# Three graph convolutions: place reads split one and three a step, index copies merged, the affine of the second layer on VectorE, powers consumed two steps later

### Which function is being tuned?

```python
def conv(h, l):                      # 50000 nodes, 128 features
    x_i = h[dst]; x_j = h[src]       # dst is sorted
    m = mlp(concatenate([x_i, x_j - x_i]), phi[l])
    agg = segment_sum(m, dst) / deg
    return mlp(agg, psi[l])
h = relu(conv(x, 0)) + (x @ proj_w + proj_b)
h = relu(conv(h, 1)) + h
x1 = layernorm(x + conv(h, 2))
# nodes without edges need only a gate, layer norm, affine, PReLU and another layer norm of their own row:
rst = layernorm(gate * skip + (1 - gate) * rst) * gamma + beta
x2 = layernorm(x1 + where(rst > 0, rst, prelu * rst))
```

### Which lines change?

The place reads are split 1 + 3 instead of 2 + 2. The first layer's three index copies a step become one copy from an array that is put together beforehand. The second layer's affine runs on VectorE, the third's stays on GpSimd. One power a step becomes one of 128 x 4 a step in the third layer alone and one of 128 x 8 every second step in the lane, both of them used two steps after they were written. The residual sum of the third layer moves to an earlier point of VectorE's step, the first half of ScalarE's part of the first lane norm moves to the second place, and lane stages and stores get one or two steps more lag.

```diff
-FETCHED = TILES // 2
+FIRST_FETCHED = 1
# places(): after src_place
+for n, index in enumerate((e.src, e.dst)):
+    dve.tensor_copy(e.first_index[:, :, n * TILES:(n + 1) * TILES], by_group(index))
+dve.tensor_copy(e.first_index[:, :, 2 * TILES:], by_group(e.src_place)[:, :, 0:FIRST_FETCHED])
# conv_pass()
-    fetch_from = 0 if first_layer else FETCHED
+    fetch_from, FETCHED = (0, FIRST_FETCHED) if first_layer else (FIRST_FETCHED, TILES - FIRST_FETCHED)
# GpSimd
                     if first_layer:
-                        stage_place(g, s)
-                        pool.tensor_copy(at_own[s][:, :], e.dst[:, cols])
-                        pool.tensor_copy(at_src[s][:, :], e.src[:, cols]).then_inc(S["staged"], 1)
+                        pool.tensor_copy(at_first[s][:, :], e.first_index[:, bass.ds(g, 1), :].rearrange("p o k -> p (o k)"))\
+                            .then_inc(S["staged"], 1)
...
-                    if not first_layer and (not isinstance(i, int) or i >= 4):
-                        wait_alone(pool, S["passed"], S["spread"], i - 3)
-                        pool.tensor_tensor(root[u % 2][:, :, :], spread[u % 2][:, :, :], power[:, :, :], ALU.pow)\
-                            .then_inc(S["root"], 1)
+                    g = live(i, 9)
+                    if g is not None and last_layer:
+                        s = (u - 9) % 4
+                        wait_alone(pool, S["passed"], S["spread"], g + 1)
+                        pool.tensor_tensor(root[s][:, :], spread[s][:, :], power[:, 0, :], ALU.pow).then_inc(S["root"], 1)
+                    m = lane(11, 3)
+                    if m is not None and not first_layer:
+                        s = ((u - 11) % 4) // 2
+                        wait_alone(pool, S["passed"], T["spread"], m + 1)
+                        pool.tensor_tensor(n_root[s][:, :, :], n_spread[s][:, :, :], power[:, :, :], ALU.pow)\
+                            .then_inc(T["root"], 1)
...
-                    m = lane(13)
-                    if m is not None and not first_layer:
+                    m = lane(14)
+                    if m is not None and last_layer:
                         affine(pool, T, c, m, n_normed, n_gam, n_aff[s])
# VectorE: after own_done(g = i), ahead of lane(5) and of the scan of total; it stood in lane_gate
+                    g = live(i, 4)
+                    if g is not None and last_layer:
+                        dve.wait_ge(S["x_in"][s], landed(g, s, 4, 16))
+                        dve.wait_ge(S["h_turned"], g + 1)
+                        dve.tensor_tensor(res[s][:, :], b_rows[:, :], x_rows[s][:, :], ALU.add).then_inc(S["residual"], 1)
# VectorE: lane_gate()
-                    if isinstance(i, int) and i == 0: ...
-                    else:
-                        wait_alone(dve, S["passed"], S["root"], i)
-                    g = live(i, 5)
+                    g = live(i, 6)
                     if g is not None and last_layer:
+                        wait_alone(dve, S["passed"], S["root"], g + 1)
                         layernorm_factors(...)
...
+                    m = lane(10)
+                    if m is not None and not last_layer:
+                        affine(dve, T, c, m, n_normed, n_gam, n_aff[s])
...
+                    for lag, n, read, norm_ in ((8, "1", "normed", ln1), (14, "2", "x2_rows", ln2)):
+                        m = lane(lag)
+                        if m is not None:
+                            wait_from(dve, T["root"], lane(8, 3) + 1)
+                            layernorm_factors(...)   # lags were 7 and 13, ahead of the stats
```

More of the change, by code:

```diff
@@ L91, in lane_of, with lane @@
     def lane_of(i):
-        def lane(lag):
+        def lane(lag, more=0):
             m = i - lag
-            return m // 2 if m % 2 == 0 and 0 <= m // 2 < LANE_GROUPS else None
+            return m // 2 if m % 2 == 0 and 0 <= m // 2 < LANE_GROUPS + more else None
         return lane
@@ L100, in run_lane_steps, with lane @@
         for s in range(slots):
-            def lane(lag, s=s):
+            def lane(lag, more=0, s=s):
                 return None if (s - lag) % 2 else k * (slots // 2) + (s - lag) // 2
@@ L126, in tiles, with by_group @@
     return ap.rearrange("p (j f) -> p j f", j=TILES)
+def by_group(index):
+    return index[:, :].rearrange("p (g j) -> p g j", j=TILES)
 def over_features(ap, width):
@@ L194, in build @@
             sb(f"e_{n}", [P, COLS], I32) for n in ("src", "dst", "src_place", "out_row"))
+        e.first_index = sb("e_first_index", [P, GROUPS, 2 * TILES + FIRST_FETCHED], I32)
         e.w2, e.dinv2, e.dinv3, e.out2, e.y1_scale, e.z_scale, e.is_end, e.is_start = (
@@ L651, in _ @@
                 link(dve.tensor_scalar(high[:, :], before[:, :], -float(HALF_COLS), None, ALU.add))
-                dve.scalar_tensor_tensor(e.src_place[:, :], scaled[:, :], float(COLS), src_high[:, :], ALU.mult, ALU.add)
+                link(dve.scalar_tensor_tensor(e.src_place[:, :], scaled[:, :], float(COLS), src_high[:, :], ALU.mult, ALU.add))
+                for n, index in enumerate((e.src, e.dst)):
+                    dve.tensor_copy(e.first_index[:, :, n * TILES:(n + 1) * TILES], by_group(index))
+                dve.tensor_copy(e.first_index[:, :, 2 * TILES:], by_group(e.src_place)[:, :, 0:FIRST_FETCHED])
                 for b in range(BATCHES):
@@ L677, in _ @@
             def _(sp):
-                sp.wait_ge(S["chain"], 11)
+                sp.wait_ge(S["chain"], 12)
                 sp.dma_start(t.place.rearrange("(p c) k -> p c k", p=P), place[:, :, :]).then_inc(S["stored"], 16)
@@ L837, in conv_pass @@
                                  "shift1 normed scaled_gamma affine positive negative residual stats2 moments2 scale2 shift2 "
-                                 "x2_rows", slots="rows_in again_in stored")
+                                 "x2_rows spread root", slots="rows_in again_in stored")
         def sb(name, shape, dt=F32, slots=2):
@@ L849, in conv_pass @@
         mask = sb("mask", [P, GROUP], BF16, 4)
-        at_src, at_own = sb("at_src", [P, TILES], I32, 8), sb("at_own", [P, TILES], I32, 8)
-        at_place, place = sb("at_place", [P, FETCHED], I32, 8), sb("place", [P, FETCHED, 2], F32, 4)
+        at_first = sb("at_first", [P, 2 * TILES + FIRST_FETCHED], I32, 8)
+        at_src, at_place = sb("at_src", [P, TILES], I32, 8), sb("at_place", [P, FETCHED], I32, 8)
+        place = sb("place", [P, FETCHED, 2], F32, 4)
         srcT, phi0, phi1, psi0, psi1, total, mean, convT = (
@@ L865, in conv_pass @@
                 sb(n, [P, GROUP]) for n in "n_rows n_again n_mixed n_aff n_neg n_res n_x2".split())
-            spread, root = sb("spread", [P, 3, TILES]), sb("root", [P, 3, TILES])
-            power = sb("power", [P, 3, TILES], slots=1)[0]
+            spread, root = sb("spread", [P, TILES], slots=4), sb("root", [P, TILES], slots=4)
+            n_spread, n_root = sb("n_spread", [P, 2, TILES]), sb("n_root", [P, 2, TILES])
+            power = sb("power", [P, 2, TILES], slots=1)[0]
         def norm(name):
@@ L911, in step @@
                         sp.dma_start(tiles(n_rows[s][:, :]), node_rows(t.x1, NODE0, lane_base + m)).then_inc(T["rows_in"][s], 16)
-                    m = lane(12)
+                    m = lane(13)
                     if m is not None and not first_layer:
-                        s = ((u - 12) % 4) // 2
+                        s = ((u - 13) % 4) // 2
                         wait_alone(sp, S["passed"], T["residual"], m - 1)
@@ L921, in step @@
                         sp.dma_start(columns_of(out_columns, at(g)), hT[s][:, :]).then_inc(S["columns_out"][s], 16)
-                    g = live(i, 9 if last_layer else 7)
+                    g = live(i, 10 if last_layer else 7)
                     if g is not None:
-                        s = (u - 9 if last_layer else u - 7) % 4
+                        s = (u - 10 if last_layer else u - 7) % 4
                         wait_alone(sp, S["passed"], S["rows"], g + 1)
@@ L935, in step @@
                         sp.dma_start(node_rows(t.x1, NODE0, g), tiles(n_x1[s][:, :])).then_inc(T["x1_out"][s], 16)
-                    m = lane(16)
+                    m = lane(18)
                     if m is not None and not first_layer:
-                        s = ((u - 16) % 4) // 2
+                        s = ((u - 18) % 4) // 2
                         wait_alone(sp, S["passed"], T["x2_rows"], m + 1)
                         sp.dma_start(node_rows(t.x2s, NODE0, lane_base + m), tiles(n_x2[s][:, :])).then_inc(T["stored"][s], 16)
-                run_lane_steps(sp, step, 4, 20, 15)
+                run_lane_steps(sp, step, 4, 20, 17)
                 for s in range(4):
@@ L957, in _ @@
                     for s in range(2):
-                        pool.memset(spread[s][:, :, :], 1.0)
+                        pool.memset(n_spread[s][:, :, :], 1.0)
                     pool.memset(power[:, :, :], -0.5).then_inc(S["filled"], 1)
```

(110 more changed lines are left out.)

### What did one profiled run look like?

The page is one execution under the profiler, slowest core; times in us unless marked ns, Lnnn a source line. Parts: engine busy times, 40 slices in busy tenths (PEclk is TensorE's granted clock), DMA queues, the critical chain, the costliest instruction groups (busy, mean ns, idle before and its releaser), DMA issues. The chain is left out here.

```text
span 9243.3 us, 141006 instructions
## 1 busy us (share of the span) xinstructions
PE 7533.0 (81%) x25143; PEld 3832.3 (41%) x25143; DVE 6350.5 (69%) x19105; ACT 4186.0 (45%) x8728; POOL 6066.7 (66%) x6527
## 2 busy tenths in 40 slices
PE   4788888788887888886899999979987779975554
PEld 1344444344443433333566666644432225532222
DVE  7334334355555677776899999978888879875555
ACT  0455555355555565556344444445543335530000
POOL 0677777688887665655555555558865556667777
PEclk8899999899998999998667776769975559975555
DMA  1577776444444444443222222238777768863332
GB/s 26 162 218 218 217 218 213 136 143 144 146 145 129 124 129 129 133 128 110 73 74 74 75 77 74 74 101 231 231 197 185 185 181 272 271 196 104 104 105 83
DMA packets 1346913, 1349.53 MB, mean 146 GB/s; under 512 B 310215, under 2 KB 958020, under 8 KB 1346764
## 3 DMA queue, kind: packets, MB, share of 16 engines
q1 hardware_dynamic: 1203420, 1110.74, 39.3%
q0 software_dynamic: 137984, 235.27, 10.8%
q10 hardware_dynamic: 5360, 1.99, 0.1%
HBM read 828.51 MB, written 528.35 MB: 147 GB/s over the span
## 5 line engine op out<-in xcount | busy, mean ns | idle before, releaser
L980 POOL DMA_INDIRECT conv_src_rows<-t_h,conv_at_src x784 | 819.0, 1045 | 233.0 <-issue 196.7
L1008 POOL TENSOR_TENSOR conv_root<-conv_spread,conv_power 128x12 f32<-128x12 f32 x218 | 543.5, 2493 | 492.0 <-DVE conv_spread L554 462.2
L1713 ACT ACTIVATE gcn_y<-bank 64x512 f32<-64x512 f32 (+1 forms) x392 | 233.0, 594 | 1364.1 <-PE bank L1650 1364.1
L1212 ACT ACTIVATE conv_phi<-bank,phi_b 128x512 f32<-128x512 f32 x588 | 404.3, 688 | 810.0 <-PE bank L1088 810.0
L1072 PE MATMUL bank<-conv_mean,psi_w 128*128 128x512 f32 x1176 | 585.3, 622 | 124.0 <-ACT conv_convT L1258 124.0
L1087 PE MATMUL bank<-conv_srcT,w_src 128*128 128x512 f32 x1176 | 643.2, 630 | 13.9 <-issue 8.7
L1635 PE MATMUL bank<-ident,gcn_summed 128*128 128x128 f32 (+1 forms) x1568 | 339.1, 357 | 353.6 <-DVE gcn_summed L1755 344.6
L1088 PE MATMUL bank<-conv_ownT,w_own 128*128 128x512 f32 x1176 | 618.6, 608 | 0.0
L1317 DVE SCALAR_TENSOR_TENSOR conv_hT<-bank,proj_b,conv_convT 128x512 f32<-128x512 f32 x98 | 73.6, 751 | 759.6 <-ACT conv_convT L1258 759.6
L1650 PE MATMUL bank<-gcn_degree,l_row 1*64 1x512 f32 (+1 forms) x784 | 589.1, 840 | 0.0
L1649 PE MATMUL bank<-gcn_agg,gcn_w 128*128 128x512 f32 (+2 forms) x784 | 579.7, 831 | 0.0
(11 more groups left out here) (340 smaller groups left out, 20081.9 us busy)
## 6 DMA issues: line engine op xcount, KB each, us to landing
conv_inv<-inv_count SPq DMA_DIRECT2D x294, 256.0 KB
t_h<-conv_rows SPq DMA_DIRECT2D x196, 256.0 KB
t_h<-conv_n_h SPq DMA_DIRECT2D x196, 256.0 KB, 2.9
gcn_mask<-same_next SPq DMA_DIRECT2D x392, 128.0 KB
gcn_res_rows<-t_x SPq DMA_DIRECT2D x196, 256.0 KB
conv_mask<-same_prev SPq DMA_DIRECT2D x196, 128.0 KB
conv_n_columns<-x_columns SPq DMA_DIRECT2D x98, 256.0 KB, 6.0
conv_n_rows<-x SPq DMA_DIRECT2D x98, 256.0 KB, 6.1
```

The costliest lines, as they stand in the source:

```text
L980: pool.indirect_dma_start(rows_[:, j * D:(j + 1) * D], None, table[:, :], bass.IndirectOffsetOnAxis(ap=index[:, j:j + 1], axis=0))\
L1008: pool.tensor_tensor(root[u % 2][:, :, :], spread[u % 2][:, :, :], power[:, :, :], ALU.pow)\
```

### What were the times without the change?

| what | value |
|---|---|
| median of three runs | 9241.79 us |
| profiled execution: its own time, its span | 9244.96 us, 9243.3 us |
| busy share of the span: PE, DVE, ACT, POOL | 81%, 69%, 45%, 66% |
| first layer, 500 to 1500 us | 72 steps |
| second layer, 1750 to 2650 us | 71 steps |
| third layer, 3100 to 4150 us | 74 steps |

### Faster or slower?

The edit saved 5.6% of the run time.

The kernel takes 8730.28 us (median of four runs, 8722.15 to 8734.5); before, 9247.09 us beside it. The ratio is 0.9439, 95% interval 0.9422 to 0.9455: 517 us less.

| stage | before us | after us | difference |
|---|---|---|---|
| ahead of layer one | 266.0 | 263.3 | -2.7 |
| layer one | 1396.7 | 1225.9 | -170.8 |
| layer two | 1313.8 | 1160.3 | -153.5 |
| layer three | 1426.5 | 1123.0 | -303.5 |
| attention pass (unchanged code) | 1759.4 | 1863.6 | +104.2 |

A forecast was written before the change was run, and what follows sets the result against it. GpSimd was taken to bound layers one and two, and TensorE's wait for the residual sum to hold layer three. 9242 - 140 - 115 - 225 + 15 = 8777 us; predicted 8780 us, range 8700 to 8930.

The forecast's parts named there:

- GpSimd bounds it and passes below TensorE: First layer: GpSimd needs some 2.1 us less a step, TensorE becomes the limit; 13.87 to 12.45 us a step, 140 us gained.
- GpSimd is full and is relieved by 1.5 us a step; TensorE takes over: Second layer: GpSimd needs some 1.5 us less, TensorE limits; 12.68 to 11.5 us a step, 115 us gained.
- TensorE waits for the residual sum, which stands behind the wait for the power: Third layer: 2.57 us wait a step; sum moved earlier and powers used later give 11.9 of 14.2 us, 225 us gained.
- TensorE's floor: Layers one and two: TensorE, busy 12.3 and 11.2 us a step, becomes the limit; steps taken as 12.45 and 11.5 us.
- longer tails and unrolled steps give back about 15 us: Cost term for the whole kernel: longer tails and unrolled steps add about 15 us to the time.
- The way to end slower: Layers two and three: reordered waits chain VectorE, ScalarE and GpSimd, some 2.5 us more a step, 9590 us; slower 0.03.

### Why the prediction came out, and which of its terms did not

The total was forecast at 8780 us (8700 to 8930) and measured at 8730. That it lies so close is in part luck, a sum of errors of opposite sign: the three layers' gains were forecast at 480 us and measured at 628, and a loss of 104 us in the attention pass was not forecast.

**Main cause.** In each layer TensorE waited for something else: 113.7 us in 1000 for gathered rows, 99.8 us in 900 for ScalarE behind GpSimd's affine, 190.5 us in 1050 for VectorE's residual sum. The change takes nearly all of these waits away: TensorE, busy 89%, 89% and 82% in the three layers' middles, is busy 100%, 97% and 99.8% of them. That is worth 628 us; the attention pass gives 104 back, and 517 us are left.

**Layer one: "GpSimd bounds it and passes below TensorE".** Right, but only just below, by some 0.1 us of a 12.0 us step (estimated from the run with the place reads split two and two again). Gain 171 us, forecast 140. In that run the layer took 1322.1 us for 1225.9, so the moved read is worth 96 of the 171. The other 75 us go with the merged index copy, one of 0.51 us (0.19 in that run) for three of 0.48, 0.48 and 0.40, which was not run alone.

**Layer two: "GpSimd is full and is relieved by 1.5 us a step; TensorE takes over".** The relief is right: the step went from 12.7 to 11.1 us. Gain 153.5 us, forecast 115. With the affine back on GpSimd the layer took 1310.6 us, +150, so without that move nearly nothing would be left of the gain. TensorE took over only almost: it is busy 97%, and GpSimd has no gap but its own issue and copies. With one place read less the layer took 1125.7 us, 35 less, and TensorE was busy all of 850 us. The read moved from layer one to layer two thus nets some 62 us.

**Layer three: "TensorE waits for the residual sum, which stands behind the wait for the power".** Right on the sum and its wait; gain 303.5 us, forecast 225. The wait for the power stands ahead of the sum in the program, but VectorE never idled in it: its long wait ahead of the sum was 181.9 us in 1050, for the step's last matmul. With the sum moved alone, and a power of 128 x 12 still in each step, the layer took 1126.3 us, within 4 us of the full change. With the sum put back alone in the kernel after it took 1316.2. What held TensorE was the place of one 0.69 us addition in VectorE's order: behind the scan that waits for the same step's last matmul, the mean and the factors. Those 1316.2 us are still 110 below the 1426.5 of before, so the other edits of this layer do shorten the way to a late sum; which of them does was not run alone, and once the sum is early they bring 3 us.

**The term that was mis-sized: TensorE's floor.** The forecast put the steps at 12.45, 11.5 and 11.9 us, each a little above TensorE's busy time per step, which is 12.3, 11.2 and 11.6 us. Measured steps are 12.0, 11.1 and 10.8 us, so the three gains came out 31, 39 and 79 us larger. Two things make busy time too large a floor. The matmuls behind a wait ran longer: in the third layer 681 and 634 ns against 592, at a mean granted clock of 0.95; this alone is 4 x (88 + 42) + 4 x 48 ns = 0.7 us a step there. The clock itself shows behind one wait in the kernel before:

```profile
3410.61 1.11 PE L579 MATMUL bank<-ident,conv_convT 128*128 128x128 f32 x4 [3.52 <-DVE conv_res L1399]
3411.51 1.06 PE L1087 MATMUL bank<-conv_srcT,w_src 128*128 128x512 f32 x1
...
3411.00:3412.00 1.00, 1.00 (x5) 0.85 (x4) 0.84 (x7) 0.00 (x0) 0.00 (x0) 0.50 0.15 47
```

Behind a wait of 3.52 us the granted clock is 0.50, the lower of the two levels (1.2 GHz), and a matmul lasts 1.06 us for 0.59. The second thing: a matmul is recorded as longer than the time to the start of the next (the profile models the ends), so each gap's tail counts as busy. TensorE's timeline in the kernel after:

```profile
3000.44 1.02 PE L1107 MATMUL bank<-conv_ownT,w_own 128*128 128x512 f32 x2
3001.30 1.02 PE L1106 MATMUL bank<-conv_srcT,w_src 128*128 128x512 f32 x2
3002.16 1.02 PE L1107 MATMUL bank<-conv_ownT,w_own 128*128 128x512 f32 x2
```

A pair starts every 0.86 us, 0.43 us a matmul, and one lasts 0.59. The Trainium skill, TensorE: Matmul & The Clock Gate, "Step-by-step: what each phase is for", says that the drain of one matmul overlaps the filling of the next; this case's 0.43 against 0.59 us agrees.

**The term that failed: "longer tails and unrolled steps give back about 15 us".** The unrolled steps gave back 104 us, in another pass, for which the forecast had no term. They lengthen VectorE's program by 410 instructions ahead of the attention loop, so the loop of 265 instructions begins at another position: counted in the program modulo 256, at 204 instead of 50. There the instruction queue moves about 5 packets of 8 KB in each of the loop's 21 rounds, and VectorE, busy 95% in the kernel before, loses 5.0 us each time (104 / 21). Shown from both sides: 102 idle memsets ahead of the loop in the kernel after move it to 50 and bring 8625.4 us, and 154 in the kernel before move it to 204 and bring 9360.14 us. With the second layer's affine back on GpSimd the loop begins at 156, all tiles of the pass at the same addresses, and the pass takes 1758.4 us for 1863.6. In every run the loop at 204 showed 115 or 116 packets in the pass, elsewhere 15 or 16. The Trainium skill, Runtime: NRT & Kernel Launch, "Instruction fetch mechanics", says that an engine other than TensorE holds two pages of 256 instructions and that a jump back to a page outside them makes it wait for a fetch; the 81 packets in 1200 us against none, and the gap at each jump, agree. Which positions are bad stays open: by the plain count the loop at 204 would end at 469, inside two pages. If only reaching into a third page costs, a loop of 265 has to begin at 248 to 255 of a page, and the count is off from the chip's by 44 to 51 (modulo 256); no run measured that.

**The way to end slower** that was named, longer waits between the engines' reordered stages, did not come: TensorE waits 21.0 us in 850 us of layer two, 1.4 us in 800 us of layer three.

### What carries over to other kernels?

Take the floor of the engine that will bind next from its undisturbed instruction spacing, here 0.43 us a matmul, not from its busy time beside waits. When TensorE waits for a small operation, ask where that operation stands in its engine's order, and what that engine waits for ahead of it, before making anything else faster. After any edit that changes the length of unrolled code, compare the stages that were not touched: packets on the instruction queue inside a loop, with "issue" idle at the loop's first instruction, were here the mark of a loop that had to be shifted.

### What did the runs show of the hardware?

- A loop of 265 VectorE instructions took about 5 us more each time round when it began at position 204 of the program (modulo 256) than at 50, with nothing changed but idle memsets ahead of it; at 156 it was as fast as at 50.
- A power on GpSimd took 2684 ns for 128 x 12, 1841 for 128 x 8 and 1291 for 128 x 4: three times the columns, about twice the time.
- A wait can cost TensorE more than its length: with 3.1 us of it every second step the mean granted clock was 0.95 for 1.00, and the matmuls behind it took 679 ns for 596. Right behind one wait of 3.52 us the clock was 0.50 and a matmul took 1.06 us for 0.59.
